# For 8 of 32 pairs of states GpSimd forms the scan's input instead of TensorE

**Profiler page.** One profiled execution on the slowest core, in us unless ns is written; L12 is line 12 of the kernel. 1 busy time (PEld: TensorE's weight loads), 2 busy tenths in 40 slices (PEclk: granted clock), 3 DMA queues, 4 the chain that ended last, 5 costly groups with the idle time before them and its releaser, 6 DMA issues.

```text
span 272.3 us, 4492 instructions
## 1 busy us (share of the span) xinstructions
PE 248.1 (91%) x1496; PEld 180.4 (66%) x1500; DVE 212.0 (78%) x397; ACT 197.6 (73%) x366; POOL 167.3 (61%) x185
## 2 busy tenths in 40 slices
PE   8799999999999999999999999998989979765654
PEld 8674884976777658667587755774778767554232
DVE  1357064899699998968998995899699996979970
ACT  2477749656489895477758999997898768964662
POOL 2122694697399569971099419991997829953220
PEclk9999999999999999999999999999999999979975
DMA  6937997838177036013010021110206003000001
GB/s 177 363 128 204 126 120 97 105 40 117 62 217 152 11 95 209 3 38 128 0 41 0 30 95 39 40 42 1 58 23 121 33 23 97 0 0 19 22 0 40
DMA packets 16793, 21.19 MB, mean 78 GB/s; under 512 B 1719, under 2 KB 14207, under 8 KB 16383
## 3 DMA queue, kind: packets, MB, share of 16 engines
q1 hardware_dynamic: 16172, 20.35, 32.3%
q10 hardware_dynamic: 598, 0.55, 0.6%
HBM read 15.76 MB, written 1.21 MB: 62 GB/s over the span
## 4 chain that ended last, share of the span: by engine, by line
PE 76%; DVE 10%; ACT 6%; DMA 3%; issue 3%; POOL 1%; SPq 0%; DVEq 0%; ACTq 0%; POOLq 0%
PE ring L1024 42%; PE d_bu L1024 19%; PE y_acc L1062 8%; DMA x_sb<-in_x 3%; ACT q_part L774 3%; DVE s_t L922 3%; DVE ff_hmax L1001 2%; PE ring L1260 2%; PE ring L1241 1%; PE y_acc L1049 1%; DVE ff_hmax L1008 1%; PE ring L1197 1%; DVE q_half L995 1%; ACT wtmp L762 1%; PE ring L1101 1%
## 5 line engine op out<-in xcount | busy, mean ns | idle before, releaser
L513 POOL TENSOR_TENSOR s_t<-s_t,c_sb 128x512 f32<-128x512 f32 x64 | 80.2, 1274 | 4.1 <-DVE s_t L922 4.1
L922 DVE TENSOR_TENSOR_SCAN s_t<-d_a,d_bu 128x512 f32<-128x512 f32 x64 | 74.2, 1203 | 7.5 <-ACT d_a L608 4.9
L1024 PE MATMUL d_bu<-diag,dtuT 128*128 128x256 f32 x256 | 61.8, 383 | 0.7 <-DVE s_t L922 0.6
L608 ACT ACTIVATE d_a<-dt_sb,a_neg 128x255 f32<-128x255 f32 x128 | 54.4, 502 | 2.4 <-DVE s_t L922 2.3
L1024 PEld LDWEIGHTS d_bu<-diag,dtuT 128*128 128x128 f32 x256 | 46.4, 190 | 10.2 <-issue 2.0
L1062 PE MATMUL y_acc<-id_f,s_t 128*128 128x128 f32 x256 | 34.5, 276 | 3.3 <-POOL s_t L513 3.3
L1024 PE MATMUL ring<-msk 128*128 128x512 bf16 x96 | 36.5, 380 | 0.0
L886 DVE TENSOR_REDUCE m_neg<-ring 128x2 f32<-128x512 f32 (+1 forms) x48 | 29.7, 677 | 5.2 <-PE ring L1024 5.2
L1062 PEld LDWEIGHTS y_acc<-id_f,s_t 128*128 128x128 f32 x256 | 29.4, 142 | 6.3 <-POOL s_t L513 4.4
L709 ACT ACTIVATE pt<-ring 128x512 f32<-128x512 f32 x48 | 25.1, 600 | 8.6 <-PE ring L1024 8.5
L503 POOL TENSOR_SCALAR_AFFINE_SELECT diag<-bT 128x512 f32<-128x512 f32 x32 | 20.4, 640 | 7.7 <-PE d_bu L1024 7.7
(11 more groups left out here) (162 smaller groups left out, 455.5 us busy)
## 6 DMA issues: line engine op xcount, KB each, us to landing
c_sb<-c_dram SPq DMA_DIRECT2D x32, 256.0 KB, 4.4
q_half<-q_part SPq DMA_DIRECT2D x12, 256.0 KB, 6.7
x_sb<-in_x SPq DMA_DIRECT2D x2, 512.0 KB, 9.5
wtmp<-in_w1T SPq DMA_DIRECT2D x1, 1024.0 KB, 4.8
wtmp<-in_w2T SPq DMA_DIRECT2D x1, 1024.0 KB, 8.0
wtmp<-in_w3T SPq DMA_DIRECT2D x1, 1024.0 KB, 4.8
out_dram<-x SPq DMA_DIRECT2D x8, 128.0 KB, 1.8
k_st<-pt SPq DMA_DIRECT2D x12, 64.0 KB, 6.8
```

The costliest lines, as they stand in the source:

```text
L513: g.tensor_tensor(s_t[:, i % STATE_SLOTS, :], s_t[:, i % STATE_SLOTS, :], c_sb[:, n % C_SLOTS, :], ALU.mult).then_inc(cm_ok, 1)
L608: s.activation(d_a[:, i % 4, j * SEQ + 1:(j + 1) * SEQ], dt_sb[:, k, b * SEQ + 1:(b + 1) * SEQ], ACT.Exp, scale=a_neg[:, k * STATE + row + ...
L922: v.tensor_tensor_scan(s_t[:, i % STATE_SLOTS, :], d_a[:, i % 4, :], d_bu[:, i % DBU_SLOTS, :], 0.0, ALU.mult, ALU.add).then_inc(scan_ok, 1)
L1024: return nc.tensor.matmul(o, w, m, start=first, stop=last)
```

**Starting point.**

| | us |
|---|---|
| median of 3 runs (lowest to highest) | 273.97 (273.74 to 275.38) |
| time of the profiled execution, and its span | 274.3, 272.3 |
| PE (TensorE) busy | 248.1 (91%) |
| DVE (VectorE) busy | 212.0 (78%) |
| ACT (ScalarE) busy | 197.6 (73%) |
| POOL (GpSimd) busy | 167.3 (61%) |
| share of the chain that ended last: PE, DVE, ACT, DMA | 76%, 10%, 6%, 3% |

**Reference program.**

```python
dt = softplus(dt_low @ dt_proj + bias)          # (4, 256 channels, 256 steps)
A = -exp(A_log)                                  # (256 channels, 16 states)
def step(state, inp):                            # over the 256 steps
    d, b, c, u = inp
    dA = exp(d[..., None] * A)
    state = state * dA + (d * u)[..., None] * b[:, None, :]
    y = einsum('bdn,bn->bd', state, c)
    return state, y
y = (y + D * u) * silu(z)
```

**Modification.** For the pairs in `DIRECT`, which are the even ones of the first two sequences (8 of 32), B is loaded broadcast from DRAM into `b_sb`, which uses the memory of `x3` (one slot), and GpSimd multiplies dt*u by it into the state's slot `s_t`. The scan of such a pair reads its input from the slot and writes over it. For these pairs there is no diagonal and no spread on TensorE; the other 24 keep both, with their slots counted by `spread_before`. The product waits for the slot to be free, which the scan of such a pair then no longer does itself. B is written to DRAM beside C. All three tables have new numbers, so that the order of steps on each engine is another one; of these only a few lines are shown.

```diff
@@ -51,6 +51,14 @@
 PT_SLOTS = 12
 DBU_SLOTS = 3
 DIAG_SLOTS = 4
+B_SLOTS = 1
+DIRECT = [n for n in range(SCANS) if n < 2 * PASS and n % 2 == 0]
+SPREAD = [n for n in range(SCANS) if n not in DIRECT]
+
+
+def spread_before(n):
+
+    return sum(m < n for m in SPREAD)
 STATE_SLOTS = 6
...
-    "dT": ([-2.663, 7.003, 14.609, 18.762], 0.0),
+    "dT": ([1.087, 9.276, 15.525, 19.905], 0.0),
...
-SCAN_LAG = {"diag": -4.362, "dbu": -0.385, "decays": -0.48, "scan": 0.0, "cmul": 0.19, "sum": 2.163}
+SCAN_LAG = {"bmul": -1.266, "diag": -5.142, "dbu": -0.164, "decays": -0.243, "scan": 0.0, "cmul": -0.726, "sum": 2.37}
...
+    ("zn", "act"): 1.589, ("bmul", "pool"): -0.914, ("dtw", "pool"): 2.057, ("ffA", "pool"): -3.677,
...
+    ("qk2", "pool"): 18.373, ("wq", "pool"): -0.416, ("z", "pool"): -1.426, ("bmul", "sp"): -4.802,
...
-        c_dram = nc.dram_tensor("c_dram", (STATE, NT * P), F32).ap()
+        bc_dram = nc.dram_tensor("bc_dram", (2 * STATE, NT * P), F32).ap()
...
+        x3 = sb("x3", [P, 2, D])
+        b_sb = [x3[:, :, :].rearrange("p a d -> p (a d)")]
...
@@ -364,6 +376,18 @@
+
+        def direct_dbu(e, queue, n):
+
+            b, m = n // PASS, DIRECT.index(n)
+            queue.wait_ge(b_ld[m % B_SLOTS], 16 * (m // B_SLOTS + 1))
+            queue.wait_ge(dtu_ok, b + 1)
+            for k in range(KD):
+                i = KD * n + k
+                if i >= STATE_SLOTS:
+                    queue.wait_ge(ns_ok, i - STATE_SLOTS + 1)
+                e.tensor_tensor(s_t[:, i % STATE_SLOTS, :].rearrange("p (j l) -> p j l", j=UNITS), dtu[:, b % 2, k:k + 1, :].to_broadcast([P, UNITS, SEQ]),
+                                b_sb[m % B_SLOTS].rearrange("p (j l) -> p j l", j=UNITS), ALU.mult).then_inc(product_ok, 1)
@@ -391,9 +415,20 @@
                 if n >= C_SLOTS:
                     sp.wait_ge(cm_ok, 2 * (n - C_SLOTS + 1))
                 sp.dma_start(c_sb[:, n % C_SLOTS, :].rearrange("p (o j l) -> p o j l", o=1, j=UNITS),
-                             c_dram[row:row + UNITS, b * SEQ:(b + 1) * SEQ].rearrange("(p o j) l -> p o j l", p=1, o=1)
+                             bc_dram[STATE + row:STATE + row + UNITS, b * SEQ:(b + 1) * SEQ].rearrange("(p o j) l -> p o j l", p=1, o=1)
                              .to_broadcast([P, 1, UNITS, SEQ]))\
                   .then_inc(c_ld[n % C_SLOTS], 16)
+
+            def load_b(n):
+
+                b, row, m = n // PASS, UNITS * (n % PASS), DIRECT.index(n)
+                sp.wait_ge(c_dr, 16 * (b + 1))
+                if m >= B_SLOTS:
+                    sp.wait_ge(product_ok, KD * (m - B_SLOTS + 1))
+                sp.dma_start(b_sb[m % B_SLOTS].rearrange("p (o j l) -> p o j l", o=1, j=UNITS),
+                             bc_dram[row:row + UNITS, b * SEQ:(b + 1) * SEQ].rearrange("(p o j) l -> p o j l", p=1, o=1)
+                             .to_broadcast([P, 1, UNITS, SEQ]))\
+                  .then_inc(b_ld[m % B_SLOTS], 16)
 
@@ -408,6 +443,8 @@
 
             for step in order_of("sp"):
                 kind, *a = step
+                if kind == "bmul" and a[0] in DIRECT:
+                    load_b(a[0])
...
-                    sp.dma_start(c_dram[:, bc], xdbl[STATE:2 * STATE, bc]).then_inc(c_dr, 16)
+                    sp.dma_start(bc_dram[:, bc], xdbl[0:2 * STATE, bc]).then_inc(c_dr, 16)
@@ -474,6 +511,8 @@
             zero = g.to_reg(0.0)
             for step in order_of("pool"):
                 kind, *a = step
+                if kind == "bmul" and a[0] in DIRECT:
+                    direct_dbu(g, pool, a[0])
...
-                if kind == "diag":
+                if kind == "diag" and a[0] in SPREAD:
 
                     n = a[0]
-                    b, row = n // PASS, UNITS * (n % PASS)
-                    if row == 0:
-                        pool.wait_ge(*emptied(("xd", b)))
-                    if n >= DIAG_SLOTS:
-                        pool.wait_ge(dbu_ok, UNITS * (n - DIAG_SLOTS + 1))
-                    g.affine_select(diag[:, n % DIAG_SLOTS, :, :, :].rearrange("p j t c -> p (j t) c"),
+                    b, row, m = n // PASS, UNITS * (n % PASS), spread_before(n)
+                    pool.wait_ge(*emptied(("xd", b)))
+                    if m >= DIAG_SLOTS:
+                        pool.wait_ge(dbu_ok, KD * (m - DIAG_SLOTS + 1))
+                    g.affine_select(diag[:, m % DIAG_SLOTS, :, :, :].rearrange("p j t c -> p (j t) c"),
                                     bT[:, b, row:row + UNITS, :].rearrange("p j (t o) -> p (j t) o", o=1).to_broadcast([P, UNITS * TPB, P]),
                                     [[0, UNITS * TPB], [1, P]], ALU.is_equal, zero, 0, -1).then_inc(diag_ok, 1)
@@ -657,7 +695,7 @@
                     b = a[0]
                     bk = bank(("dT", b))
                     if b >= 2:
-                        act.wait_ge(dbu_ok, STATE * (b - 1))
+                        act.wait_ge(dbu_ok, KD * spread_before(PASS * (b - 1)))
                     s.activation(dtuT[:, b % 2, :, :].rearrange("p t d -> p (t d)"), bk[:, :], ACT.Copy).then_inc(freed["act"], 1)
                 if kind == "dt":
                     if b >= 2:
                         dve.wait_ge(filled, fill_no[("dT", b - 2)] + 1)
+                        dve.wait_ge(product_ok, KD * sum(n < PASS * (b - 1) for n in DIRECT))
                     v.tensor_tensor(dtu[:, b % 2, :, :], dt_sb[:, :, bc], u_sb[:, :, bc], ALU.mult).then_inc(dtu_ok, 1)
                 if kind == "wq":
...
                     for k in range(KD):
                         i = KD * n + k
                         dve.wait_ge(da_rdy, UNITS * (i + 1))
-                        dve.wait_ge(dbu_ok, i + 1)
-                        if i >= STATE_SLOTS:
-                            dve.wait_ge(ns_ok, i - STATE_SLOTS + 1)
-                        v.tensor_tensor_scan(s_t[:, i % STATE_SLOTS, :], d_a[:, i % 4, :], d_bu[:, i % DBU_SLOTS, :], 0.0, ALU.mult, ALU.add).then_inc(scan_ok, 1)
+                        if n in DIRECT:
+                            dve.wait_ge(product_ok, KD * DIRECT.index(n) + k + 1)
+                            src = s_t[:, i % STATE_SLOTS, :]
+                        else:
+                            unit = KD * spread_before(n) + k
+                            dve.wait_ge(dbu_ok, unit + 1)
+                            src = d_bu[:, unit % DBU_SLOTS, :]
+                            if i >= STATE_SLOTS:
+                                dve.wait_ge(ns_ok, i - STATE_SLOTS + 1)
+                        v.tensor_tensor_scan(s_t[:, i % STATE_SLOTS, :], d_a[:, i % 4, :], src, 0.0, ALU.mult, ALU.add).then_inc(scan_ok, 1)
...
                     if t0 == 0:
                         dve.wait_ge(filled, fill_no[("dT", BATCH - 1)] + 1)
+                        dve.wait_ge(product_ok, KD * len(DIRECT))
...
             def spread_dbu(n):
 
-                b, row = n // PASS, UNITS * (n % PASS)
-                if row == 0:
-                    pe.wait_ge(*emptied(("dT", b)))
-                pe.wait_ge(diag_ok, n + 1)
+                b, m = n // PASS, spread_before(n)
+                pe.wait_ge(*emptied(("dT", b)))
+                pe.wait_ge(diag_ok, m + 1)
                 for k in range(KD):
-                    i = KD * n + k
-                    if i >= DBU_SLOTS:
-                        pe.wait_ge(scan_ok, i - DBU_SLOTS + 1)
+                    unit = KD * m + k
+                    if unit >= DBU_SLOTS:
+                        last_read = KD * SPREAD[(unit - DBU_SLOTS) // KD] + (unit - DBU_SLOTS) % KD
+                        pe.wait_ge(scan_ok, last_read + 1)
                     for t in range(TPB):
-                        last = mm(d_bu[:, i % DBU_SLOTS, :].rearrange("p (j l) -> p j l", j=UNITS)[:, :, t * P:(t + 1) * P],
-                                  dtuT[:, b % 2, t, k * P:(k + 1) * P], diag[:, n % DIAG_SLOTS, :, t, :])
+                        last = mm(d_bu[:, unit % DBU_SLOTS, :].rearrange("p (j l) -> p j l", j=UNITS)[:, :, t * P:(t + 1) * P],
+                                  dtuT[:, b % 2, t, k * P:(k + 1) * P], diag[:, m % DIAG_SLOTS, :, t, :])
                     last.then_inc(dbu_ok, 1)
...
-                if kind == "dbu":
+                if kind == "dbu" and a[0] in SPREAD:
                     spread_dbu(a[0])
```

More of the change, by code:

```diff
@@ L75 @@
 PLACE = {
[L76 to L87, removed]
@@ L88 @@
-    "dtu": ([-26.56, 4.503, 8.368, 14.374], 0.0),
-    "dT": ([-2.663, 7.003, 14.609, 18.762], 0.0),
[L90 to L120, removed]
+    "conv": ([-110.958, -34.463, -15.212, -8.418], 0.0),
+    "ln1": ([-73.431, -34.065], 0.0),
+    "ln1x": ([-64.124, -18.278], 0.0),
+    "xproj": ([-78.013, -22.36, 3.56, 3.701], 0.0),
+    "xT": ([-35.939, 19.68], 0.0),
+    "dt": ([-61.73, -2.611, 6.439, 12.329], 0.0),
@@ new lines @@
+    "qkv": ([-33.539, -4.691], 0.0),
+    "qk2": ([-47.67, -17.51], 0.0),
+    "qkd": ([-37.193, -1.137], 0.0),
+    "qks": ([-17.94, 1.555], 0.0),
+    "dtw": ([-25.461, -6.036, 0.877, 11.513], 0.0),
```

(54 more changed lines are left out.)

**Predicted.** TensorE was taken to bound 40 to 156 us; 13.8 to 15.4 us saved there, limited by VectorE to 9.4 and to 8 net, gave 273.97 - 8 = 266 us, in 8 of 10 cases 260 to 273 us.

**After the run.** Run time went up by 8.7%.

| | before | after |
|---|---|---|
| median of 4 runs (lowest to highest), us | 274.68 (273.74 to 277.95) | 299.11 (297.28 to 301.78) |
| profiled execution and its span, us | 274.3, 272.3 | 298.86, 296.9 |
| after / before, with 95% interval | | 1.0872 [1.0782, 1.0962] |

The kernel became 24.4 us slower, where 8 us less were forecast.

The account below looks back on a forecast made before the run.

Parts of the forecast that it names:

- 8 us less were forecast: Whole kernel: a 9.4 us gain in the stretch from 40 to 156 us, partly lost behind it, 8 us net.
- the forecast 13.8 to 15.4 us: TensorE, first 16 pairs: 8 pairs lose their spreads of 1.73 to 1.92 us each, all on the path.
- as forecast from the multiplication by C: GpSimd: 16 products of the multiplication by C's form, at 1.274 us each, 20.4 us.
- VectorE's work is unchanged: VectorE, 40 to 156 us: its work stays at 101.27 us, so the full TensorE saving will not be had.
- GpSimd's sum: GpSimd gains 20.4 us and loses 5.1 us, so 15.3 us more: 95 us in about 102 us, nearly full.
- the 95%: VectorE, 40 to 156 us: if it reaches 95% busy, the stretch takes 106.6 us, a gain of 9.4 us.
- The rival that was named: GpSimd's in-order products wait for slots and delay scans, about 280 us; slower by over 1% had chance 0.14.

**Why the prediction was wrong.**

**The main cause.** The change is two things that the prediction took for one: an exchange of work, and a new order of every engine's steps. The new order with no product at all, TensorE spreading all 32 pairs as before, took 295.4 us against 275.2 us, between 1.066 and 1.091 times as long. The exchange on top of it brings 299.1 us: nothing is gained, where about 14 us of TensorE's time were to be, while VectorE, which was busy for 89% of the stretch of the first 16 pairs already, had 18.4 us more to do (232.3 against 213.9 us). The two don't simply add. In the order of before, the exchange took 307.9 us with early loads of B and 313.2 us with later ones, against about 275 us without it. So the exchange gains nothing in the new order and costs over 30 us in the order of before, where its products were only put in, at one place. And the new order costs 20 us without the exchange, but with it it is the better of the two by about 9 us, so how the 24.4 us divide depends on which of the two is counted first.

**What was right.** TensorE did fill the stretch of the first 16 pairs (98.58 of 98.6 us), and its spreads did shrink by 14.4 us, inside the forecast 13.8 to 15.4 us. A product did take 1.28 us, as forecast from the multiplication by C.

**The step that failed first: "VectorE's work is unchanged".** It grew by 20.3 us, from 212.0 to 232.3 us; with the new order alone it was 213.9 us. A scan that reads its input from PSUM takes 1.20 us; the 16 that read it from the state's slot took 1.88 us, 10.8 us more in sum. The four steps of the softplus, which read two inputs from SBUF in either kernel, took 9.6 us instead of 2.7. The form of the scan was the same, but both of its inputs were now in SBUF, and then it and GpSimd's instructions hold each other up. The trace of the kernel after shows this instruction by instruction; GpSimd first, then the first of VectorE's two scans in place:

```profile
140.74 1.26 POOL L389 TENSOR_TENSOR s_t<-dtu,x 128x512 f32<-128x512 f32 x1
141.96 1.55 POOL L541 TENSOR_SCALAR_AFFINE_SELECT diag<-bT 128x512 f32<-128x512 f32 x1
```

```profile
141.53 1.55 DVE L967 TENSOR_TENSOR_SCAN s_t<-d_a,s_t 128x512 f32<-128x512 f32 x1
```

The scan lasted 1.55 us: 0.47 us until GpSimd's product ended at 142.00, then 1.08 us of its own. The diagonal behind the product, 0.63 us in other places, took 1.55 us, because it got through only behind that scan and ended at 143.51. The second scan waited for it in turn: the two took 3.06 us together, to 144.59, again 1.08 us behind the diagonal. That it is the inputs, and not the work in place, was shown by putting the decays of half of these scans into PSUM: those took 1.21 us, their neighbours 1.20 to 3.42 us. With 1.20 us at best, two inputs in SBUF aren't slow in themselves. The kernel took 292.8 instead of 299.1 us, with intervals that overlap, and VectorE's softplus steps gave back more of its work (5.9 us) than these scans (4.1 us). The same edit in the order of before brought 307.9 down to 300.0 us, with intervals that don't overlap and softplus steps of 0.685 us in both, so there the difference is that of the scans. The Trainium skill, page "SBUF — State Buffer", section "Who interferes with whom", says that a VectorE instruction with two SBUF inputs contends with a GpSimd instruction that reads SBUF, and that one with at most one SBUF input, outside VectorE's two-port modes, does not. The trace agrees: 1.88 us against 1.20 and 1.21 us.

**The step beside it: GpSimd's sum.** The forecast was 15.3 us more, 20.4 us of products less 5.1 us of diagonals. It was 28.5 us. The products were as forecast (20.2 us), but the diagonals cost as much for 24 as before for 32 (20.9 and 20.4 us), and the multiplications by C took 86.7 instead of 80.2 us: with all scans reading PSUM, the same order has them at 80.3 us, so this is the other side of the same contention. The products also cost where no scan contends: with the products made but read by nobody, every scan from PSUM, the kernel took 302.7 us against 295.4 us without them. That is 7 us, with intervals that overlap a little, for 20.5 us more work on GpSimd, as all 32 diagonals were kept there.

**What bound the stretch instead.** The prediction warned that VectorE would have 101.27 us of work in a stretch of about 102 us, and still counted on 8 us, as if VectorE could be kept at 95% with nothing added. Measured, VectorE was busy for 102.52 of 107.2 us in the stretch of the first 16 pairs, 96%, and TensorE for 86.80. So the 95% was reached; what failed is that VectorE's work there grew, from 87.90 to 102.52 us. TensorE's saving was real and became idle time. The chain that ended last, in that stretch of the kernel after (50 to 157 us), by line:

```profile
by line: DVE s_t L967 18.8%; issue 12.9%; DVE m_neg L925 12.7%; POOL s_t L551 9.0%; PE ring L1070 9.0%; DVE wtmp L878 7.6%; DVE w_q L896 4.3%; POOL wtmp L371 3.7%; PE d_bu L1070 3.5%; DVE dt_sb L880 2.5%; POOL s_t L389 2.4%; DVE w_q L897 2.
```

Before, that chain was TensorE's alone. Now VectorE leads it, with its scans (18.8%), the row maxima of attention (12.7%) and the softplus (7.6%), and 12.9% is time in which the engine waited for nothing that the profile shows. With the decays of half of the scans in PSUM, that stretch fell to 99.9 us, about the 98.6 us of before, and VectorE's work in it from 102.52 to 92.61 us.

**The step that was not there: the new order.** The prediction priced the order at nothing. Of the 24.6 us by which the span grew, 16.0 us lie outside the stretch of the first 16 pairs: 5.8 us ahead of the first scan, which didn't wait for a product, 5.1 us behind the last, 5.1 us in pairs 16 to 31, which have none. With the new order alone the span grew by 19.7 us: TensorE's idle time rose from 24.2 to 38.0 us, its busy time by 5.9 us, and the chain was still TensorE's at 62% rather than 76%. That is not all a cost within the kernel after: the order was made for the exchange, and without it TensorE's first spread waits 2.10 us for a copy that ScalarE makes late. Nor is it the late beginning by itself. With the order of before at the beginning and at the end, the first scan came 10.8 us earlier and the sixth pair's at the same time as without that (82.14 and 82.37 us, against 74.01 us in the kernel before); the kernel took 298.2 us. With the order of before on GpSimd and SyncE alone it took 305.5 us (300.7 to 308.8). Other mixtures of the two orders on TensorE, ScalarE and VectorE weren't tried on the chip, so which steps cost the 20 us stays open.

**The rival that was named.** The prediction's strongest way to a slower kernel, about 280 us, was that products wait on GpSimd for a slot to be summed, hold up what stands behind them, and so let the scans wait. The scans did wait for products in the order of before: for 16.3 us in the run of 307.9 us, where the chain of the stretch has 19.8% on GpSimd's multiplications by C and 11.5% on its products, where TensorE had all of it in the kernel before. But no product waited for a slot: the only idle time of GpSimd ahead of one was for the loads of B, 5.2 us in that run and 3.4 us in the kernel after. In the kernel after, the scans waited for a product for 2.1 us in all, and the path lies more on VectorE (26% of the whole chain, 10% before) than on GpSimd (9%, 1% before). Whether products further ahead would have served the order of before wasn't tried.

**What to carry to other kernels.**

Before moving an operand from PSUM to SBUF, or work onto GpSimd, ask which VectorE instructions then read two inputs from SBUF while GpSimd runs; here 16 such scans took 10.8 us more on VectorE, and GpSimd's multiplications and diagonals 12 us more (6.5 and, for 24 at 0.64 us, 5.5), against the 14 us that TensorE was spared. A unit saved on the engine that bounds a stretch is worth only the slack of the next one, and VectorE had 89% of that stretch already. And a rewritten order of steps is a change of its own: run it once without the rest, before any reason is given for the rest.

**What the runs showed of the hardware that was not expected.**

A VectorE instruction with two inputs in SBUF can last longer than several GpSimd instructions beside it. In the kernel after, a softplus step took 6.49 us, where its kind took 0.685 us before; it ended while GpSimd ran its instructions back to back:

```profile
64.45 2.06 POOL L533 TENSOR_TENSOR pt<-attn_sb,pt 64x512 bf16<-64x512 f32 x1
66.48 2.50 POOL L551 TENSOR_TENSOR s_t<-s_t,c_sb 128x512 f32<-128x512 f32 x2
68.94 2.50 POOL L389 TENSOR_TENSOR s_t<-dtu,x 128x512 f32<-128x512 f32 x2
71.39 1.08 POOL L541 TENSOR_SCALAR_AFFINE_SELECT diag<-bT 128x512 f32<-128x512 f32 x1
```

```profile
65.49 6.49 DVE L878 SCALAR_TENSOR_TENSOR wtmp<-wtmp 128x512 f32<-128x512 f32 x1
```

It ended at 71.98 us, behind the two multiplications and the two products. The scans in place never waited so long in this trace (the longest took 2.31 us). That it waited for GpSimd is read from the overlap alone, and why this one had to wait so long is not shown.

TensorE's idle time also cost speed behind it. The scan that came behind that softplus step on VectorE let TensorE wait for 5.58 us in the kernel after. Then the matmuls of attention started every 0.43 us, where later they start every 0.22 us. The granted clock from 60 to 80 us was 1.00 in the kernel before and 0.84 in the kernel after: it was still 1.00 from 70 to 72 us, fell during that wait and was 0.50 from 74 to 80 us, which is 1.2 GHz, the lower of the two levels.

```profile
76.72 2.08 PE L1070 MATMUL d_bu<-diag,dtuT 128*128 128x256 f32 x4 [5.58 <-DVE s_t L967]
78.59 0.63 PE L1070 MATMUL ring<-msk 128*128 128x512 bf16 x1
79.02 0.63 PE L1070 MATMUL ring<-k_st,q_half 96*128 96x128 bf16 x4
...
83.69 0.38 PE L1070 MATMUL ring<-msk 128*128 128x512 bf16 x1
83.91 0.39 PE L1070 MATMUL ring<-k_st,q_half 96*128 96x128 bf16 x4
```
